# Another order of the calls in the tail of a four-layer block, on four engines

### What is the reference?

```
x = x + cross_attention(x, side)        # 16 heads of 16, softmax over 256 masked keys + 1 own key, Wo
x = x + layernorm(x + relu(x @ W1[l] + b1) @ W2[l] + b2) * gamma[l] + beta[l]     # adapter, 64 wide
x = x + x @ weight[s].T + bias[s]                                                 # linear by subject
x = x + softmax(mask(tanh(x @ W1 + b1) @ v)) @ x / count                          # masked pooling
# x: (32, 256, 256), side: (32, 256, 256), all float32; l, s and the mask's kind are drawn by batch
```

### What does the change do?

Only the order of calls changes, and only from step 3 on (in steps -2 to 2 the new explicit lists of names repeat the old order). No instruction is added or taken away, and the buffers and PSUM banks are the same. `num0`, `num1` are the transposes that bring batch t-1's weighted sums back to tokens, `nv0`, `nv1` the numerators on VectorE, and `lin0`, `lin1` the linear product. In the call with t = B-1 = 3, stage E is batch 2, F is batch 1 and G is batch 0; in that with t = B they are batches 3, 2 and 1. `want` and `chosen` only choose calls by name.

TensorE:

```diff
-            step(B - 1, 1, without=("x2T", "x1T", "lin0", "lin1", "pT", "pool", "pool_rest",))
...
+            step(B - 1, 1, "scores0", "scores1", "pv1", "h", "scores2", "scores3")
+            step(B - 1, 1, "num0", "num1", "ad", "scores4", "scores5", "aT", "scores6")
+            step(B - 1, 1, "pv0")
+            step(B - 1, 1, "srep", "scores7", "wo")
             step(B, 0, "pv1")
             step(B - 1, 1, "x2T")
+            step(B, 0, "num0", "num1")
             step(B - 1, 1, "x1T")
+            last("aT", 0, 2)
             step(B - 1, 1, "lin0")
-            step(B, 0, "num")
             step(B, 0, "h")
-            last("aT", 0, 2)
+            last("aT", 1)
             step(B - 1, 1, "lin1")
-            last("aT", 1)
-            step(B - 1, 1, "pT")
             last("wo", 0)
+            last("wo", 1)
             step(B, 0, "ad")
-            last("wo", 1)
             last("x1T", 0, 1)
             last("x1T", 1, 1)
-            step(B - 1, 1, "pool")
+            step(B - 1, 1, "pT")
             last("h", 0)
             last("h", 1)
-            step(B, 0, "srep")
             last("ad", 0, 3)
             last("ad", 1)
-            step(B - 1, 1, "pool_rest")
-            step(B, 0, "x2T")
+            step(B, 0, "srep", "x2T")
+            step(B - 1, 1, "pool", "pool_rest")
             last("x2T", 0, 8)
             last("x2T", 1, 4)
-            pe.wait_ge(sem("x2f"), done(B - 2, 2))
-            keep_busy(9, M[2])
+            last("idle", 0, 9)
             step(B, 0, "lin0", "lin1")
             last("lin", 0, 1)
+            step(B, 0, "pT")
             last("lin", 1)
             step(B + 1, 1, "srep")
-            step(B, 0, "pT")
             last("srep", 0, 4)
+            step(B, 0, "pool", "pool_rest")
             last("srep", 1)
-            step(B, 0, "pool", "pool_rest")
             step(B + 1, 1, "pT")
             last("pT", 0, 1)
             last("pT", 1)
```

GpSimd (the split of the adapter's weights `w` is cut into four calls, each with its own wait, and the other calls are moved):

```diff
-                if go("E", "w"):
+                    if want("adapter3"):
...
+                if go("E", "w1"):
                     pool.wait_ge(*gathered("wad", t - 1))
                     pool.wait_ge(sem("h_pe"), done(t - 2))
-                    late = t == B
-                    if not late:
-                        pool.wait_ge(sem("ad_pe"), done(t - 2))
-                    twice = w1raw[t - 1].unsqueeze(2).to_broadcast([P, NC2, 2, A1])
                     hi(w1p[0][:], twice).then_inc(sem("whi"), 1)
-                    if late:
-                        pool.wait_ge(sem("ad_pe"), done(t - 2))
+
+                if go("E", "w2"):
+                    pool.wait_ge(sem("ad_pe"), done(t - 2))
                     hi(w2p[0][:], w2raw[t - 1]).then_inc(sem("whi"), 1)
+
+                if go("E", "w1lo"):
+                    pool.wait_ge(sem("whi"), done(t - 1, 2, 1))
+                    lo(w1p[1][:], twice, w1p[0][:]).then_inc(sem("wlo"), 1)
+
+                if go("E", "w2lo"):
                     pool.wait_ge(sem("whi"), done(t - 1, 2))
-                    lo(w1p[1][:], twice, w1p[0][:]).then_inc(sem("wlo"), 1)
                     lo(w2p[1][:], w2raw[t - 1], w2p[0][:]).then_inc(sem("wsplit"), 1)
...
+            step(B - 1, 1, "tv")
+            step(B - 1, 1, "xb", "rstd", "w1", "w2", "w2lo")
+            step(B - 1, 1, "w1lo", "x1b2")
+            late_masks()
             step(B, 0, "xb")
-            pool.wait_ge(sem("pv_done"), done(B - 1, 2))
-            for b in range(1, B):
-                mask_rows(b)
-            step(B, 0, "w")
+            step(B - 1, 1, "linear_split3")
+            step(B, 0, "w1", "w1lo")
+            step(B, 0, "w2", "w2lo")
             last("x1b2", 0)
             last("x1b2", 1)
             step(B, 0, "rstd")
```

ScalarE:

```diff
-            step(B - 1, 1, without=("x1b", "p3T", "pe3", "yn", "x2Thi", "x1Thi",))
...
+            step(B - 1, 1, "eself")
+            step(B - 1, 1, "unit0", "unit1", "unit2", "unit3")
+            step(B - 1, 1, "th", "pvt1", "h", "unit4", "unit5", "unit6", "unit7", "unit8", "unit9", "unit10",
+                 "unit11", "aThi", "unit12", "pvt0")
+            step(B - 1, 1, "unit13", "unit14", "unit15")
             step(B - 1, 1, "yn")
             step(B, 0, "pvt1")
-            step(B - 1, 1, "x1Thi")
-            step(B - 1, 1, "x2Thi")
-            step(B - 1, 1, "pe3")
-            step(B - 1, 1, "x1b")
-            step(B, 0, "h")
+            step(B - 1, 1, "pe3", "x2Thi", "x1Thi")
             last("aThi", 0)
             last("aThi", 1)
+            step(B, 0, "h")
             step(B, 0, "th")
-            step(B - 1, 1, "p3T")
+            step(B - 1, 1, "x1b")
             last("x1Thi", 0)
             last("x1Thi", 1)
             last("x1b", 0)
+            last("x1b", 1)
             last("h", 0)
             last("h", 1)
-            last("x1b", 1)
+            step(B - 1, 1, "p3T")
             step(B, 0, "yn")
             scaled(0)
             step(B, 0, "x2Thi")
@@ -1610,12 +1737,12 @@
             step(B, 0, "pe3")
             step(B + 1, 1, "th")
             last("th", 0)
+            step(B, 0, "p3T")
             last("th", 1)
-            step(B, 0, "p3T")
+            scaled(1)
             step(B + 1, 1, "pe3")
             last("pe3", 0)
             last("pe3", 1)
-            scaled(1)
             last("p3T", 0)
             last("p3T", 1)
```

VectorE:

```diff
-            step(B - 1, 1, without=("outs", "x3a", "r3", "x1", "x2f", "x2Tlo", "x1Tlo",))
-            step(B - 1, 1, "x1")
...
+            step(B - 1, 1, "earg", "x3b", "sc", "nv0")
+            step(B - 1, 1, "hlo", "nv1", "att", "y", "stats", "aggr", "aTlo")
+            step(B - 1, 1, "masked", "x1")
             step(B - 1, 1, "x2f")
-            step(B - 1, 1, "x1Tlo")
-            step(B - 1, 1, "x2Tlo")
-            step(B - 1, 1, "x3a")
             step(B, 0, "nv0")
             last("att", 0)
+            step(B - 1, 1, "x2Tlo", "x1Tlo")
             step(B, 0, "nv1")
             last("att", 1)
+            step(B - 1, 1, "x3a")
             last("aTlo", 0)
-            step(B, 0, "hlo")
-            step(B, 0, "x3b")
             last("aTlo", 1)
+            step(B - 1, 1, "r3")
+            step(B, 0, "x3b", "hlo")
             last("x1", 0)
+            last("x1", 1)
             step(B, 0, "y")
-            last("x1", 1)
-            step(B, 0, "sc")
             last("x1Tlo", 0)
             last("x1Tlo", 1)
-            step(B, 0, "stats")
-            step(B, 0, "aggr")
-            step(B - 1, 1, "r3")
+            step(B, 0, "stats", "aggr")
+            step(B, 0, "sc")
             last("hlo", 0)
             last("hlo", 1)
             last("y", 0)
+            last("y", 1)
             last("stats", 0)
+            last("stats", 1)
             last("veps", 0)
-            last("y", 1)
-            last("stats", 1)
             last("veps", 1)
+            step(B, 0, "x2f")
             last("yn", 0)
-            step(B, 0, "x2f")
             last("yn", 1)
+            step(B, 0, "masked")
             last("x2f", 0)
             last("x2f", 1)
-            step(B, 0, "masked")
             last("x2Tlo", 0)
             last("x2Tlo", 1)
             step(B, 0, "x3a")
             step(B + 1, 1, "x3b")
-            step(B + 1, 1, "sc")
             step(B, 0, "r3")
             step(B + 1, 1, "x3a")
+            step(B + 1, 1, "sc")
+            last("sc", 0)
             step(B + 2, 0, "x3b")
-            last("sc", 0)
+            step(B + 1, 1, "masked")
             last("sc", 1)
-            step(B + 1, 1, "masked")
             last("masked", 0)
             last("masked", 1)
-            step(B + 1, 1, "p3T")
-            step(B + 1, 1, "r3")
+            step(B + 1, 1, "p3T", "r3")
             last("r3", 0)
+            step(B + 1, 1, "outs")
             last("r3", 1)
-            step(B + 1, 1, "outs")
             last("outs", 0)
             last("outs", 1)
```

More of the change, by code:

```diff
@@ L310, in block4, with at_work, chosen @@
         block = ctx.enter_context(nc.Block())
[L313 to L318, removed]
+        def at_work(t):
+            return {n: 0 <= t + o < B for n, o in zip("ABCEFG", (2, 1, 0, -1, -2, -3))}
+        def chosen(on, only):
+            return (lambda stage, name: on[stage] and (not only or name in only)), (
+                lambda name: not only or name in only)
         def half(i):
@@ L433, in tokens_load @@
                         sp.dma_start(xsin[odd][:], xsT3[t + 3]).then_inc(sem(f"ld_xs{odd}"), 16)
-                if not t == -1:
+                if want("tokens") and not t == -1:
                     tokens_load()
@@ L461, in step @@
                         sp.dma_start(o4[t - 3], ob[odd][:]).then_inc(sem(f"stored{odd}"), 16)
-            steps(sp, step)
-            step(B - 1, 1, without=("out",))
+            step(-2, 0)
+            step(-1, 1)
+            step(0, 0)
+            step(1, 1)
+            step(2, 0)
+            step(B - 1, 1, "put1", "xr")
             step(B, 0, "xr")
@@ L765, in step @@
```

(86 more changed lines are left out.)

645 lines of the change are left out of this document (401 added, 244 removed).

### What does the profiler show before the change?

How to read it: one execution, slowest core, us unless ns; L and a number is a source line. 1 busy time by engine, 2 the same in 40 slices (tenths; PEclk the granted TensorE clock), 3 DMA queues, 4 the chain that set the end, 5 groups by cost and what they waited for, 6 DMA issues and landing times.

```text
span 155.0 us, 3518 instructions; the slowest of 8 cores (148.2 to 155.0 us)
## 1 busy us (share of the span) xinstructions
PE 136.5 (88%) x1177; PEld 113.6 (73%) x1177; DVE 108.1 (70%) x259; ACT 84.6 (55%) x185; POOL 95.2 (61%) x119
## 2 busy tenths in 40 slices
PE   6999799749998989999989999998982999879892
PEld 6999698538875768978967768966651988669671
DVE  5466989866588085697367987429617478698973
ACT  3437221027664296476756867597877066733650
POOL 8816099607695426499964549999699518361030
PEclk9999969986999999999999999999998699999999
DMA  4665536497632845332652000610020510002006
GB/s 140 162 244 174 183 130 212 70 362 247 198 137 56 313 189 171 133 126 84 143 196 64 6 1 1 192 53 2 4 68 0 153 51 6 0 0 68 0 6 203
DMA packets 12202, 17.63 MB, mean 114 GB/s; under 512 B 2272, under 2 KB 9384, under 8 KB 12184
## 3 DMA queue, kind: packets, MB, share of 16 engines
q1 hardware_dynamic: 10064, 11.15, 22.0%
q0 software_dynamic: 1616, 5.85, 12.7%
q10 hardware_dynamic: 504, 0.40, 0.9%
HBM read 9.91 MB, written 1.05 MB: 71 GB/s over the span
## 4 chain that ended last, share of the span: by engine, by line
PE 52%; DVE 16%; issue 10%; DMA 9%; ACT 8%; ACTq 1%; SPq 1%; DVEq 0%
PE M L481 9%; DMA xsin<-in_xsT 6%; PE ST L481 4%; PE PV L481 4%; PE ST L596 4%; PE PV L596 4%; DMA qst<-mT 3%; ACT pt L1324 3%; DVE mx L1718 3%; PE ST L615 3%; PE SN L596 2%; PE M L489 2%; PE SN L708 2%; PE SN L481 2%; PE M L646 1%
## 5 line engine op out<-in xcount | busy, mean ns | idle before, releaser
L1324 ACT ACTIVATE pt<-ST 128x512 f32<-128x512 f32 x26 | 14.6, 602 | 12.3 <-PE ST L615 12.2
L1718 DVE TENSOR_REDUCE mx<-SN 128x2 f32<-128x512 f32 x26 | 16.8, 680 | 3.3 <-PE SN L619 3.2
L1718 DVE TENSOR_REDUCE mx<-M 128x2 f32<-128x512 f32 x18 | 11.8, 684 | 2.1 <-PE M L619 2.1
L615 PE MATMUL ST<-qst,kst 64*128 64x256 f32 x52 | 9.4, 314 | 4.2 <-DMA qst<-mT 3.0
L1051 POOL TENSOR_TENSOR ss<-xsin,ss 128x512 fp32r<-128x512 f32 x3 | 3.8, 1282 | 14.0 <-ACT ss L1297 14.0
L1324 ACT ACTIVATE pt<-M 128x512 f32<-128x512 f32 x18 | 10.2, 600 | 2.8 <-PE M L615 2.1
L615 PEld LDWEIGHTS ST<-qst,kst 64*128 64x128 f32 x52 | 6.3, 185 | 7.0 <-issue 5.5
L1718 DVE TENSOR_REDUCE mx<-ST 128x2 f32<-128x512 f32 x14 | 9.3, 681 | 0.7 <-remote 0.7
L619 PE MATMUL SN<-kst,qst 63*128 63x256 f32 x52 | 9.5, 319 | 0.0
L481 PE MATMUL M<-kst,x2T 128*128 128x320 f32 x20 | 5.1, 371 | 3.4 <-issue 3.1
L1324 ACT ACTIVATE pt<-SN 128x512 f32<-128x512 f32 x14 | 8.0, 607 | 0.1
(11 more groups left out here) (305 smaller groups left out, 449.8 us busy)
## 6 DMA issues: line engine op xcount, KB each, us to landing
qst<-qp SPq DMA_DIRECT2D x18, 128.0 KB
kst<-kp SPq DMA_DIRECT2D x15, 128.0 KB
xsin<-in_xsT SPq DMA_DIRECT2D x3, 512.0 KB, 5.9
xr<-in_x SPq DMA_DIRECT2D x4, 256.0 KB
qst<-aT SPq DMA_DIRECT2D x6, 128.0 KB
kst<-x1T SPq DMA_DIRECT2D x6, 128.0 KB
out<-ob SPq DMA_DIRECT2D x3, 256.0 KB, 2.3
qst<-mT SPq DMA_DIRECT2D x28, 2.0 KB
```

Of the source, the lines that this page charges most:

```text
L615: keys = nc.tensor.matmul(keys_bank(t, 2 * pair + e)[:, half * S:half * S + S], kst[par][lo_:lo_ + MROW + 1, pair, half * P:half * P + P], ...
L1324: nc.scalar.activation(pt[:, g, :, j, :], keys_bank(t, s)[:].rearrange("p (h q) -> p h q", h=2), ACT.Exp, scale=SCALE).then_inc(sem("exp_d ...
L1718: nc.vector.tensor_reduce(out=mx[odd][:, :, 8 * (s // 8) + PH * (1 - s % 2) + s // 2 % PH], in_=rows_bank(t, s)[:].rearrange("p (h k) -> p ...
```

### How long did it take before?

| | before |
|---|---|
| time, median of 3 runs (us) | 157.79 (156.89 to 158.57) |
| time of the profiled execution (us) | 156.82 |
| span of its slowest core, core 0 (us) | 155.0 |
| spans of all cores (us) | 148.2 to 155.0 |
| TensorE matmul busy, share of the span | 136.5 us, 88% |
| VectorE / ScalarE / GpSimd busy | 70% / 55% / 61% |
| mean granted TensorE clock, core 0 | 0.967 |

### What was expected?

It took the tail as bound by order and latency, not an engine's work; -1.5 - 1.7 + 1 + 0.5, about -1.7 us, taken as -1.9 with earlier exponentials, gave 155.9 us (153.7 to 158.2).

### Did it help?

New time over old: 1.0376, so slower.

| | before | after |
|---|---|---|
| time, median (us) | 157.45 (156.89 to 158.57) | 163.85 (162.36 to 165.01) |
| ratio, 95% interval | 1 | 1.0376 (1.0287 to 1.0465) |
| profiled execution (us) | 156.82 | 165.01 |
| spans of the eight cores (us) | 148.2 to 155.0 | 154.0 to 163.2 |
| mean granted clock of the slowest core | 0.967 | 0.924 |

In some executions one die runs longer at a lower clock than the other, or the time lies over 1.5% above the kernel's fastest; the ratios with an interval leave these out (both profiled executions above are among them), and where too few others were left only the medians are given.

What follows compares the result with a forecast made beforehand.

Steps and rivals of the forecast that it cites:

- The numerators of batch 3 fill TensorE's hole: Behind batch 3's last weighted sums: its transposes fill TensorE's idle stretch, gaining 1.7 us by order and 1.5 by clock.
- Most of it is given back before the end: Later in the tail: pooling costs about 1 us, VectorE's moved mask steps another 1 us or so, partly returned.
- 1 us for the pooling: Batch 0's pooling now stands whole ahead of the transposes of batch 3's normalised rows: about 1 us back.
- another 1 us for VectorE's mask addition and maximum: These two steps move ahead of batch 3's residual on VectorE: another 1 us or so lost, partly returned later.
- The 0.5 us that it had returned near the end: Near the end batch 2's mask no longer waits for batch 3's second score, leaving +0.5 us in the sum.
- The tail as a whole: Sum of the tail's terms, -1.5 - 1.7 + 1 + 0.5: about -1.7 us.
- a little from the earlier exponentials: Ahead of the tail: exponentials run earlier, a small gain that takes the sum from -1.7 to -1.9 us.
- The strongest way to the other side: VectorE does batch 3's numerators before batch 1's low part; hole moves, clock falls: 159.3 us; slower by over 1%: 0.13.

### Why was the prediction wrong?

It forecast 155.9 us (153.7 to 158.2) and a gain; the time was 163.85 us, a ratio of 1.038.

The main cause of the outcome lies ahead of the part that the prediction weighed, in the calls of step 3 up to the end of batch 3's exponentials: the head, from the start of batch 0's linear product to the last copy of batch 3's weighted sums. What follows is the tail. With the head alone in the new order, and the tail in the old one, the kernel took 163.12 us, ratio 1.038. In the head of the changed kernel TensorE waits for the low part of batch 1's hidden layer (2.16 us of idle time on all eight cores; before, the longest idle time there was 0.7 us, for something else), the second adapter product begins 2.6 us later, and the granted clock is at its lower level for 6.8 us on every core, and for none before. That low part is late for three reasons that come together. GpSimd holds up a small addition of VectorE (2.57 to 2.92 us instead of 0.23 to 0.63), and ScalarE's exponentials now stand behind what waits for it, so that the hidden layer is ready 8.16 us into the head instead of 6.33. VectorE now makes batch 2's first numerators ahead of the low part, which begins at 9.38 us instead of 6.36. And there it meets a GpSimd instruction and takes 1.50 us instead of 0.74. The head grew from 17.90 to 22.91 us in the mean of the eight cores, 5.0 us. By a kernel in which only some cores lose their clock there, with nothing else different between them, one dip costs about 1.2 us (18.5 to 19.7 us) and two cost 2.7 (to 21.2); so about half of the 5.0 us is waiting and half the clock.

Point by point:

- **The numerators of batch 3 fill TensorE's hole: right.** The transposes ran at once, the clock stayed at 1.00 where it had been 0.55, and from the last copy of the weighted sums to batch 3's last residual addition it took 9.57 us (124.06 to 133.63) instead of 12.36 (116.23 to 128.59). That is 2.8 us earlier; "some 3 us" was forecast, 1.5 for the clock and 1.7 for the order. On a core of the kernel before that kept its clock it took 10.90 us, so it was 1.5 for the clock and 1.3 for the order. (The hole itself ran from 116.59 us, where TensorE's last product ended, and not from 116.23.)
- **Most of it is given back before the end: right in kind, too small in size.** From that addition to the transposes of batch 3's normalised rows it took 10.16 us (to 143.79) instead of 7.48 (to 136.07), 2.7 us given back. On the five cores of the changed kernel whose clock stayed up there it took 9.09 us, against 7.45 before: 1.6 us are the order, as the whole pooling of batch 0 stands in front, and the other 1.1 us a new dip of the clock that three cores had. The prediction had 1 us for the pooling. It had another 1 us for VectorE's mask addition and maximum, which cost nothing there, since VectorE was done with them 0.69 us before the transposes came. The 0.5 us that it had returned near the end did not come: from there to VectorE's last instruction it was 16.80 us against 16.71.
- **The tail as a whole: -0.3 us in the mean of the cores (36.58 to 36.33), not -1.7.** With no dip of the clock in it the tail took 35.08 us before and 35.45 after. The new order of the tail is itself 0.4 us slower, and makes a dip rarer at its beginning (on seven of eight cores before, on none after). Behind the new head there was even less to win: there the old tail took 34.89 us in the mean of the cores, 1.4 less than the new one; TensorE's hole was 2.2 us long there instead of 3.1.
- **The part ahead of it gives "a little from the earlier exponentials": the step that failed.** It was put at -0.2 us and measured +5.0. The prediction gave the moved calls there this one term, with no row behind it, and put nothing for GpSimd's split of the adapter's weights, which the change cuts into four calls. That cut has a wait in it that is looser than the old one. In the kernel before, that wait alone raised the time to a ratio of 1.023 (1.009 to 1.037): a pause of 0.08 us between two of GpSimd's instructions was gone, and VectorE's addition of 32 columns took 2.9 us instead of 0.6.
- **No single edit there is the cause.** With ScalarE's move alone put back (its small exponential again behind the first two units of exponentials) the kernel took 158.49 us, ratio 0.995. With GpSimd's wait put back too it took 164.23 us, ratio 1.039. With a third put back, VectorE's low part ahead of batch 2's first numerators, it took 157.69 us, ratio 1.004. What goes with the time in these kernels is not an edit but TensorE's idle time there: in the two fast ones it was 0.90 and 0.69 us and no core's clock fell, in the slow one 1.86 us and five of eight fell. It was long where VectorE's low part met a long GpSimd instruction near its start (1.44 us, and 1.50 in the changed kernel, instead of 0.50 and 0.82). With the looser wait alone in the kernel before, it was 1.13 us and three of eight fell.
- **The strongest way to the other side** was named as TensorE's hole behind batch 3's last weighted sums that only moves, so that the clock falls all the same, with 159.3 us. A hole did open and the clock did fall, but ahead of those sums and by another chain, and the hole in question was filled.

On the clock, the Trainium skill (TensorE: Matmul & The Clock Gate, "What's actually happening") says that the array falls from 2.4 to 1.2 GHz after it has been idle. The traces agree on the direction: on all eight cores the clock was 1.00 up to the idle 2.16 us and 0.50 behind them.

Three things stay open. Head and tail together account for 4.8 us in the mean of the cores, and the medians of the time lie 6.4 us apart; the stretch ahead of the head varied from 95.4 to 97.9 us between the profiled executions, and the time is that of the slowest core. Why the kernel with two edits taken back is 6.4 us above before on its slowest core and only 3.0 us in the mean was not settled beyond this, that dips of the clock add up on single cores. And why a VectorE instruction gets through behind one GpSimd instruction or is held through four was seen only from outside, by the pause of 0.08 us ahead of the first of them.

### What carries over to other kernels?

Read a reordering from its first moved call, not from the one that promises the gain, and go through the waits that a mere cutting of a call into pieces loosens or tightens: where two engines hold each other up, an earlier start can be a loss. Ask of each moved call what TensorE will wait for when it comes, since an idle stretch is paid twice, once as waiting and once in the clock behind it. And compare stretches core by core at fixed marks: 17.9 us against 22.5 to 23.3 for the same stretch on all eight cores showed at once what a time that varies by 2 us between executions hides.

### What did the runs show of the hardware that was not expected?

A VectorE addition of two SBUF operands (32 columns) was held through four GpSimd instructions, not only to the end of the one at work: 2.57 to 2.92 us in the changed kernel, until GpSimd paused for 0.08 us. In the kernel before it took 0.23 to 0.63 us and ended 0.05 us behind the end of the one GpSimd instruction that it met, although the next followed without a pause. Over all kernels run, how far ahead of it that instruction had begun does not tell the two apart (0.15 to 0.55 us where it got through on 48 cores, 0.27 to 0.67 us where it was held on 40). A pause of 0.08 us of GpSimd just ahead of that instruction does: it was there on all 48 cores and on none of the 40. Why is open.

The low part of batch 1's hidden layer, a subtraction of two SBUF operands (256 columns), took from 0.45 to 1.50 us in the kernels run, and on all eight cores of all eleven kernels it ended 0.27 to 0.29 us behind the end of a GpSimd instruction. Batch 2's low part took 0.42 us where it met none. So its length was set by how much of GpSimd's instruction was left.

The clock's dips are a matter of each core: with the same instructions and idle times within 0.05 us of each other (1.85 to 1.89 us), three cores kept their clock and five lost it. Near the end of the kernel with ScalarE's move taken back, after 1.89 us of idle time of TensorE, the same eight matmuls took 3.44 us on core 0 (first fence) and 1.96 us on core 1 (second):

```profile
147.45 3.44 PE L696 MATMUL PV<-pt,p3T 128*128 128x256 f32 x8
```

```profile
143.45 1.96 PE L696 MATMUL PV<-pt,p3T 128*128 128x256 f32 x8
```

That is the second hole of the new order, in front of the transposes for batch 2's pooling, where the kernel before idled 0.35 us; it costs 1.5 us on the cores whose clock falls.
